# Expert layer on one core: order of the split work on DVE, POOL and ScalarE, and a longer ring of Gelu pieces

### What is the reference?

```python
xn = layernorm(xt)
xe = xn[None] * ln_g[:, None] + ln_b[:, None]
h = gelu(einsum('end,edh->enh', xe, W1) + b1[:, None], approximate=False)   # E, D, H = 8, 128, 512
y = einsum('enh,ehd->end', h, W2) + b2[:, None]
out = (weights * selected y of the top 2).sum(axis=1)
```

### Which lines change?

The high part of an expert's second matrix is made by ACT after that expert's last Gelu, no longer by POOL. POOL copies the high parts of an expert's odd pieces first, adds the scaled outputs of two experts before in between, and then makes the tokens and first weights of the expert two ahead. DVE makes the low parts of the first four Gelu pieces ahead of the next expert's tokens and first weights, those of the other four behind them, and that of the second matrix last (for the first expert still first). The ring of Gelu pieces has seven places.

```diff
@@ -99,7 +99,7 @@
     "values_ps": [("n0_v_ps", 3), ("l1_v_ps", 2)],
 
     "act_copied": [("n0_v", 3), ("fold_turned", 2), ("fold_made", 1), ("kvpad_ready", 2), ("gT_ready", 2),
-                   ("m2_xT", 2), ("nd_T", 2)],
+                   ("m2_xT", 2), ("m2_w2_high", E - 1), ("nd_T", 2)],
 
     "dve_made": [("loc_sum", 1), ("loc_ready", 2),
                  ("topi_ready", 1), ("l1_v", 2), ("x1_tok", 2), ("n1_tok", 2), ("g_tok", 2)],
@@ -110,7 +110,6 @@
 
     "expert_rows": [("cw_stored", 16), ("cw_even", 16 * (E // 2))],
     "pool_gathered": [("v_gathered", KV * T), ("m2_summed", 2 * (E - 2))],
-    "pool_rounded": [("low_bias", 4), ("m2_w2_high", E - 1)],
 
     "stack_ps": [("n0_st_ps", 16), ("n1_st_ps", 16)],
     "stack_rounded": [("n0_xh", 16), ("n1_xh", 16)],
@@ -339,7 +338,10 @@
         hid_high = arena_r[:, 0:8 * N].rearrange("p (b k n) -> p b k n", b=2, k=FC)
         hid_low = [v.rearrange("p (k n) -> p k n", k=FC) for v in
                    (pT_parts[:, :], tabs_parts[:, 0:4 * N])]
-        hid_ring = (aT[:, 0:HALF], aT[:, HALF:N], arena[:, 8 * N:8 * N + HALF], arena[:, 8 * N + HALF:9 * N])
+        hid_ring = (aT[:, 0:HALF], aT[:, HALF:N], arena[:, 8 * N:8 * N + HALF], arena[:, 8 * N + HALF:9 * N],
+                    tabs[:, 4 * N:4 * N + HALF], tabs[:, 4 * N + HALF:5 * N],
+                    convw[:, :, :].rearrange("p k c -> p (k c)")[:, 19 * P:23 * P])
+        RING = len(hid_ring)
         cw_rows = (xT, convw[:, :, :].rearrange("p k c -> p (k c)")[:, 11 * P:11 * P + N])
         cw_dram = nc.dram_tensor("cw_rows_dram", (E, N), F32, kind="Internal").ap()
         scaled = vaug[:, :, :].rearrange("p t c -> p (t c)")[:, 0:N]
@@ -352,7 +354,7 @@
 
         def hidden(e, c):
 
-            return cut(hid(1), e, c) if e in (0, E - 1) else hid_ring[c % 4]
+            return cut(hid(1), e, c) if e in (0, E - 1) else hid_ring[(2 * FC * (e - 1) + c) % RING]
         wpart2 = qr[:, :, :, :].rearrange("p b (a c) n -> p b a (c n)", a=2)
 
 
@@ -712,32 +714,34 @@
                     if e == 0 and i == 0:
                         token_root("nb", 1)
 
-            def second_high(e):
-
-                if e >= 2:
-                    pool.wait_ge(*at("m2_fc2", 2 * (e - 1)))
-                copy(w2part[:, e % 2, 0, :, :], fw2[:, e, :, :]).then_inc(S("m2_w2_high"), 1)
+            def high_part(e, c):
+
+                pool.wait_ge(*at("m2_hidden", 2 * FC * e + c + 1))
+                if e == 1:
+                    pool.wait_ge(*at("m2_low", cell(e, c)[0] + FC + 1))
+                copy(cut(hid_high[:, e % 2], e, c), hidden(e, c)).then_inc(S("m2_high_pool"), 1)
+
+            def add_scaled(e, i):
+
+                pool.wait_ge(*at("m2_scaled", 2 * e + i + 1))
+                if i == 0 and e >= 2:
+                    pool.wait_ge(*at("m2_summed", 2 * (e - 1)))
+                v = halves(out_sum)[i]
+                pool.tensor_tensor(v, v, halves(scaled)[i], ALU.add).then_inc(S("m2_summed"), 1)
 
             expert_input(0)
             expert_input(1)
-            for e in range(E):
-                if 1 <= e < E - 1:
-                    expert_input(e + 1)
-                    w_high(e + 1)
-                if e < E - 1:
-                    second_high(e)
-                    for c in range(1, 2 * FC, 2):
-                        pool.wait_ge(*at("m2_hidden", 2 * FC * e + c + 1))
-                        if e == 1:
-                            pool.wait_ge(*at("m2_low", cell(e, c)[0] + FC + 1))
-                        copy(cut(hid_high[:, e % 2], e, c), hidden(e, c)).then_inc(S("m2_high_pool"), 1)
-                if e >= 2:
-                    for i in range(2):
-                        pool.wait_ge(*at("m2_scaled", 2 * (e - 1) + i + 1))
-                        if i == 0 and e >= 3:
-                            pool.wait_ge(*at("m2_summed", 2 * (e - 2)))
-                        v = halves(out_sum)[i]
-                        pool.tensor_tensor(v, v, halves(scaled)[i], ALU.add).then_inc(S("m2_summed"), 1)
+            for e in range(E - 1):
+                for c in range(1, 2 * FC, 2):
+                    high_part(e, c)
+                    if c <= 3 and e >= 3:
+                        add_scaled(e - 2, c // 2)
+                if e + 2 < E:
+                    expert_input(e + 2)
+                    w_high(e + 2)
+            for e in (E - 3, E - 2):
+                for i in range(2):
+                    add_scaled(e, i)
 
             def count(dst, pattern, mult):
                 return pool.iota(dst, pattern, base=0, channel_multiplier=mult, allow_small_or_imprecise_dtypes=True)
@@ -949,6 +953,14 @@
                 x_high(1)
                 router_exp(pre)
                 act.preload_act_table(func)
+                def second_high(e):
+
+                    if e == 0:
+                        act.wait_ge(*at("fw_in", 32))
+                    if e >= 2:
+                        act.wait_ge(*at("m2_fc2", 2 * (e - 1)))
+                    act.activation(w2part[:, e % 2, 0, :, :], fw2[:, e, :, :], ACT.Copy).then_inc(S("m2_w2_high"), 1)
+
                 for e in range(E):
                     if 1 <= e < E - 1:
                         x_high(e + 1)
@@ -957,8 +969,10 @@
                         act.wait_ge(*at(f"{pre}_fc1", n + 1))
                         if e >= 2 and c == 0:
                             act.wait_ge(*at(f"{pre}_fc2", 2 * (e - 1)))
-                        if 1 <= e < E - 1 and n >= 2 * FC + 4:
-                            act.wait_ge(*at("m2_low", n - 3))
+                        if 1 <= e < E - 1 and n >= 2 * FC + RING:
+                            act.wait_ge(*at("m2_low", n + 1 - RING))
+                        if n == 2 * FC + 4:
+                            act.wait_ge(*at("cw_stored", 16))
                         b = col("L2_ffn_b1", FC * e + cell(e, c)[0])
                         act.activation(hidden(e, c), ps[:, c % 4, :], func, bias=b).then_inc(S("m2_hidden"), 1)
                         if c % 2 == 0 and e < E - 1:
@@ -966,6 +980,8 @@
                                 act.wait_ge(*at("m2_low", cell(e, c)[0] + 1))
                             act.activation(cut(hid_high[:, e % 2], e, c), ps[:, c % 4, :], func,
                                            bias=b).then_inc(S("m2_high_act"), 1)
+                    if e < E - 1:
+                        second_high(e)
                     if e == 0:
                         for i in range(2):
                             act.wait_ge(*at(f"{pre}_cwt_ps", i + 1))
@@ -2093,11 +2109,11 @@
                 dve.tensor_tensor(w2part[:, e % 2, 1, :, :], fw2[:, e, :, :], w2part[:, e % 2, 0, :, :].bitcast(F32),
                                   ALU.subtract).then_inc(S("m2_w2_low"), 1)
 
-            def hidden_lows(e):
+            def hidden_lows(e, cells):
 
                 if e >= 2:
                     dve.wait_ge(*at("m2_fc2", 2 * (e - 1)))
-                for c in range(2 * FC):
+                for c in cells:
                     dve.wait_ge(*at("m2_hidden", 2 * FC * e + c + 1))
                     dve.wait_ge(*at(("m2_high_act", "m2_high_pool")[c % 2], FC * e + c // 2 + 1))
                     dve.tensor_tensor(cut(hid_low[e % 2], e, c), hidden(e, c), cut(hid_high[:, e % 2], e, c).bitcast(F32),
@@ -2152,13 +2168,15 @@
             dve.tensor_tensor(cw[:, :, :], ex[:, :, :], over_experts(rsm[:, :]), ALU.mult).then_inc(S("m2_cw"), 1)
             for e in range(E - 1):
                 if e:
+                    hidden_lows(e, range(FC))
                     x_low(e + 1)
                     w_low(e + 1)
-                second_low(e)
-                hidden_lows(e)
-                if e:
+                    hidden_lows(e, range(FC, 2 * FC))
+                    second_low(e)
                     scale_outputs(e - 1)
                 else:
+                    second_low(0)
+                    hidden_lows(0, range(2 * FC))
                     for i in range(2):
                         dve.wait_ge(*at("m2_b2_ps", i + 1))
                         v = aK[:, 4 * i:4 * i + 4, :]
```

### What did one profiled run look like?

How to read it: one execution, slowest core, us unless ns; L and a number is a source line. 1 busy time by engine, 2 the same in 40 slices (tenths; PEclk the granted TensorE clock), 3 DMA queues, 4 the chain that set the end, 5 groups by cost and what they waited for, 6 DMA issues and landing times.

```text
span 511.6 us, 9656 instructions
## 1 busy us (share of the span) xinstructions
PE 460.2 (90%) x3493; PEld 337.1 (66%) x3493; DVE 351.4 (69%) x893; ACT 250.0 (49%) x500; POOL 196.8 (38%) x239
## 2 busy tenths in 40 slices
PE   5999999899899999987698889987889999999984
PEld 4277776536577777765497676855569764677973
DVE  3878887468966668838366799666772673866466
ACT  1758787263355655561183766566641225110630
POOL 7742235204512423213252566766666243321000
PEclk9999999899999999998799799999999999889998
DMA  7000000000000000026000032222131000000001
GB/s 286 29 2 2 1 3 1 1 2 2 0 1 3 1 1 2 2 70 259 1 1 2 1 106 82 83 82 69 38 101 42 21 1 0 2 1 1 0 1 41
DMA packets 5784, 17.21 MB, mean 34 GB/s; under 512 B 602, under 2 KB 1762, under 8 KB 5354
## 3 DMA queue, kind: packets, MB, share of 16 engines
q1 hardware_dynamic: 5738, 16.60, 9.5%
HBM read 16.04 MB, written 0.56 MB: 32 GB/s over the span
## 4 chain that ended last, share of the span: by engine, by line
PE 64%; DVE 16%; ACT 8%; issue 7%; POOL 4%; POOLq 0%; DVEq 0%; ACTq 0%
PE ps L1051 57%; PE ps L1209 3%; PE ps L1061 3%; ACT aT L963 2%; ACT arena_r L967 2%; ACT arena L963 1%; DVE kr L2082 1%; POOL arena_r L540 1%; DVE tabs_parts L2103 1%; DVE nmx L1979 1%; PE ps L1179 1%; DVE arena L1882 1%; ACT arena L919 1%; DVE nmx L2183 1%; DVE st L1738 1%
## 5 line engine op out<-in xcount | busy, mean ns | idle before, releaser
L1051 PE MATMUL ps<-kr,qr 128*128 128x512 f32 (+3 forms) x328 | 96.5, 404 | 13.3 <-ACT arena_r L967 9.8
L1051 PEld LDWEIGHTS ps<-kr,qr 128*128 128x128 f32 x328 | 60.4, 193 | 36.6 <-ACT arena_r L967 11.4
L1979 DVE TENSOR_REDUCE nmx<-ps 128x1 f32<-128x512 f32 x64 | 43.6, 684 | 18.7 <-PE ps L1051 18.2
L906 ACT ACTIVATE pT<-ps 128x512 f32<-128x512 f32 x64 | 38.2, 598 | 35.7 <-PE ps L1051 34.6
L605 POOL TENSOR_TENSOR tabs<-vaug,ones 128x151 f32<-128x151 f32 x32 | 14.6, 455 | 61.4 <-PE ps L1051 39.6
L1051 PE MATMUL ps<-first 128*128 128x256 f32 (+2 forms) x132 | 35.7, 416 | 0.7 <-issue 0.4
L817 ACT ACTIVATE pT<-ps,lowbias,islow 128x512 fp32r<-128x512 f32 x32 | 24.5, 780 | 23.6 <-PE ps L1051 22.0
L1882 DVE CUSTOM_DVE_ANT_0 arena<-ps,tabs 128x320 f32<-128x320 f32 (+1 forms) x64 | 28.9, 458 | 9.5 <-PE ps L1051 9.4
L963 ACT ACTIVATE aT<-ps,first 128x512 f32<-128x512 f32 x24 | 16.8, 701 | 34.9 <-DVE tabs_parts L2103 18.9
L874 ACT ACTIVATE arena<-arena,nmx 128x320 f32<-128x320 f32 (+1 forms) x64 | 32.3, 533 | 2.4 <-DVE nmx L1882 2.4
L1209 PE MATMUL ps<-ident,arena 128*64 128x128 f32 (+2 forms) x176 | 30.2, 276 | 0.8 <-DVE pT L1847 0.6
(11 more groups left out here) (345 smaller groups left out, 1107.5 us busy)
## 6 DMA issues: line engine op xcount, KB each, us to landing
fw<-in_m_w_dram SPq DMA_DIRECT2D x2, 2048.0 KB, 10.1
fw<-in_m_w_dram SPq DMA_DIRECT2D x16, 256.0 KB, 3.0
xT<-cw_rows_dram SPq DMA_DIRECT2D x4, 512.0 KB
convw<-in_convw_dram SPq DMA_DIRECT2D x1, 1600.0 KB, 10.8
convw<-cw_rows_dram SPq DMA_DIRECT2D x3, 512.0 KB, 4.0
rows<-in_rows_dram SPq DMA_DIRECT2D x1, 584.0 KB, 6.7
xT<-in_xT_dram SPq DMA_DIRECT2D x1, 512.0 KB, 3.5
out_dram<-aK SPq DMA_DIRECT2D x2, 256.0 KB, 2.3
```

The source lines that it names most:

```text
L906: act.activation(pT[:, u % 8, :], ps[:, 4 + u % 2, :], ACT.Exp).then_inc(S("n1_p"), 1)
L1051: return pe.matmul(dst, lhsT, rhs, start=start, stop=stop, skip_group_check=True)
L1979: dve.tensor_reduce(nmx[:, s // NH8, s % NH8:s % NH8 + 1], ps[:, s % N1_S, :], AX.X, ALU.max, negate=True).then_inc(S("n1_nmx"), 1)
```

### What were the times without the change?

| | before |
|---|---|
| time, median of 3 runs | 511.35 us (511.29 to 511.71) |
| the profiled execution's own time, and its span | 513.29 us, 511.6 us |
| whole span, busy: PE, DVE, ACT, POOL | 460.2, 351.4, 250.0, 196.8 us |
| 343.7 to 358.4 us, busy: PE, DVE, ACT, POOL | 12.14, 10.22, 8.17, 9.80 us of 14.70 |
| granted clock in that stretch, share of full | 1.00 |
| POOL's copies of high parts of Gelu pieces there | 0.87 to 1.05 us each |

### Faster or slower?

The edit saved 0.83% of the run time.

| | before | after |
|---|---|---|
| time, median | 511.32 us (8 runs) | 506.56 us (8 runs) |
| ratio after to before | | 0.9917, 95% interval 0.9897 to 0.9937 |
| the profiled execution's own time, and its span | 513.29 us, 511.6 us | 506.88 us, 504.7 us |
| DVE busy, whole span | 351.4 us | 363.5 us |

The kernel is 4.8 us faster; 10 us had been forecast. DVE does the same 893 instructions as before and is busy 12.1 us longer with them.

What follows compares the result with a forecast made beforehand. The prediction took a loop through POOL to bound the 14.68 us expert cycle, and PE at 11.4 us after the change. 511.35 us less 13.1, plus 2 for the start and 1 for mutual slowing, gave 501.3 us, range 498.5 to 506.5.

Steps and rivals of the forecast that it cites:

- The direction and its mechanism: Expert cycle of 14.68 us: POOL's sums, then its next input, hold DVE's token difference; cutting this loop is faster, chance 0.93.
- The step that failed: Expert cycle: DVE's 10.22 us and ScalarE's 8.17 plus about 0.6 fit under 11.4 us, so PE should set the pace.
- Four shorter cycles: Expert cycles after the loop is cut: four at 3.3 us less each, 13.1 us gained.
- One microsecond in all: Allowance over the whole kernel for DVE and POOL slowing each other more: 1 us added.
- The loss at the first experts: Second matrix's low part waits for ScalarE, and four Gelu differences precede the third expert's token difference: 2 us lost.
- The way to slower that the prediction named: Expert cycle: denser POOL work stretches differences from 0.69 to 1.05 us, cycle stays 14.7 us, 513 us total; slower, chance 0.04.

### Why was the prediction wrong in size?

**The direction and its mechanism were right.** The forecast said that the cycle of 14.68 us was closed by POOL: it added up scaled outputs, only then made the next expert's tokens, and DVE's token difference (the low part of the tokens) came right behind. With POOL's old order alone put back into the changed kernel, the cycle is 13.9 us and the time 510.7 us against 511.7 of before in the same session and 506.6 with the whole change. So POOL's running ahead carries nearly the whole gain in time, though only about half of it in the cycle (0.8 of 1.56 us).

**The step that failed: that DVE's 10.22 us of work in a cycle would fit under PE's 11.4 us, so that PE would set the pace.** It didn't: in the changed kernel DVE is busy 13.12 us of a cycle of 13.12 us with the same instructions. The 10.22 us had been read from a profile in which DVE waited 4.5 us of each cycle, for the most part while POOL worked. The change removed those waits, and with them the condition for the 10.22. A difference of two tensors in SBUF, 0.68 us alone, takes 1.1 us and up to 1.8 us beside POOL, while DVE's scaling of outputs out of PSUM stays at 0.68 us each. The cycle is set by the joint work of DVE and POOL.

This is the main cause of the small gain. Of the 13.1 us of a cycle, DVE's instructions account for 8.3 us as they run alone and for 4.8 us of stretching beside POOL. Moving 1.2 us of POOL's work for each expert to ScalarE, with nothing left out, shortened the cycle from 13.1 to 11.9 us and the time from 506.6 to 501.1 us. With POOL's sums of scaled outputs left out but for 8 columns, the cycle was 11.1 us with PE busy throughout, and the time 498.3 us. Putting work back on POOL, the high part of the second matrix, lengthened the cycle to 13.5 us.

The stretching could be seen before the change. In the cycle of 14.68 us it was about 1.6 us (an estimate by the same count) and is part of the 10.22: both weight differences took 1.09 us there, beside POOL's copies:

```profile
345.19 1.09 DVE L2087 TENSOR_TENSOR qr<-fw,qr 128x512 fp32r<-128x512 f32 x1
345.72 1.05 POOL L540 TENSOR_SCALAR arena_r<-aT 128x512 fp32r<-128x512 f32 x1
346.21 1.09 DVE L2093 TENSOR_TENSOR tabs_parts<-fw,tabs_parts 128x512 fp32r<-128x512 f32 x1
```

The page "SBUF — State Buffer" of the Trainium skill, section SBUF: two separate sides, says that a DVE instruction with two SBUF inputs and a POOL instruction that reads SBUF share ports that are an exclusive lock: the one that starts first has it for the whole instruction, and the other is blocked. The trace agrees on who is stretched: DVE's differences and POOL's instructions, but not DVE's scaling. It doesn't bear out that one waits for the whole of the other: a difference and a copy that take turns need 1.02 us together, where the difference alone takes 0.60 us from start to start and the copy alone 0.58 us (342.57 to 343.15 us in the run with POOL's old order), 1.18 us in all. Why they overlap by that much is not shown.

**The sizes.** Four shorter cycles were put at 13.1 us; the four between the token differences for the fourth and for the last expert went from 58.6 us (314.47 to 373.06) to 52.0 us (319.08 to 371.12), a gain of 6.6 us. One microsecond in all had been left for DVE and POOL slowing each other more; measured from PE's pace of 11.1 us, it is about 2 us in each cycle. That is the term that was mis-sized. The loss at the first experts, put at 2 us, was 1.0 us at the start of the third expert's first product (309.75 to 310.71). Together the last expert's first product starts 5.6 us earlier (379.17 to 373.61), which the measured 4.8 us of the medians matches within the spread of the runs; the two profiled spans differ by 6.9 us, of which 1.3 us arise behind that point, in work that the change does not touch.

**The way to slower that the prediction named** let each of the eight Gelu differences grow from 0.69 to 1.05 us: 2.9 us on top of 10.22, so 13.1 us of DVE's work for each expert, and DVE's old waits on top, 513 us in all. The mechanism was the one that came. That its 13.1 us is also the measured figure is in part luck: in the cycle from 345.31 us two of the eight stayed at 0.68 us, and the longest took 1.78. The waits were gone, as POOL was ahead, so that the stretch ate half of the expected gain (the cycle fell by 1.56 us, not 3.3) and not all of it.

**Parts that gave nothing.** The ring of seven places (507.2 us with four, cycle 13.1 us in both) was not needed. Doing half of the Gelu differences ahead of the tokens cost time: with the tokens first the cycle was 13.1 us as well, but the kernel took 503.9 us, 2.7 us less, as PE started the third expert 1.1 us and the last 3.5 us earlier. That a pace set by other engines bites later when PE is served first is my reading of these starts; the time is measured.

### What carries over to other kernels?

Busy times taken while two engines alternate through waits do not hold once the waits are gone. Before counting that two engines' work fits side by side, look at which length their instructions ran where they were seen at the same time: here one kind of instruction stood at 0.68 us and at 1.09 us in the same trace of before. If DVE's instructions with two SBUF inputs and POOL's SBUF work both fill most of a cycle, add what each POOL instruction costs DVE in such a place, and move POOL's work to an engine that has room: 1.2 us moved to ScalarE was worth 1.2 us here, a copy of 0.62 us more on POOL cost 0.4 us. When a loop between engines is cut, try each part alone: here one part of four carried nearly all of the gain in time and one cost time; the other two changed it by less than the runs spread.

### What did the runs show that was not expected?

POOL's making of the tokens for a later expert, 1.21 us alone, took 3.20 us, which is more than one DVE instruction of waiting: from 345.86 us on it stood through DVE's token difference, weight difference and first Gelu difference, and the next Gelu difference, from 348.07 us, took 1.53 us. I read from this that POOL got its turn only there; the trace gives no event for a turn.

```profile
345.86 3.20 POOL L712 TENSOR_SCALAR bT<-nT,first 128x1024 f32<-128x1024 f32 x1
...
348.07 1.53 DVE L2119 TENSOR_TENSOR pT_parts<-aT,arena_r 128x512 fp32r<-128x512 f32 x1
```

A fall of the granted clock cost nothing that can be seen while DVE set the pace. In one cycle of the changed kernel it was 0.87 on average, between its levels of 1.2 and 2.4 GHz, and PE's group of 24 matmuls took 7.30 us and not 5.76, yet that cycle was 12.7 us long, no longer than the others:

```profile
360.92 7.30 PE L1067 MATMUL ps<-kr,qr 128*128 128x512 f32 x24 [1.83 <-DVE qr L2103]
...
371.12 1.63 DVE L2098 TENSOR_TENSOR kr<-cT,kr 128x1024 fp32r<-128x1024 f32 x1
```
